# Quantising the scalers of the feed-forward weights at other places in the first batch of a decoder layer

**Profiler page.** How to read it: one execution, slowest core, us unless ns; L and a number is a source line. 1 busy time by engine, 2 the same in 40 slices (tenths; PEclk the granted TensorE clock), 3 DMA queues, 4 the chain that set the end, 5 groups by cost and what they waited for, 6 DMA issues and landing times.

```text
span 1095.9 us, 17718 instructions
## 1 busy us (share of the span) xinstructions
PE 1031.4 (94%) x6280; PEld 669.7 (61%) x6280; DVE 760.2 (69%) x1684; ACT 486.3 (44%) x587; POOL 432.4 (39%) x462
## 2 busy tenths in 40 slices
PE   8999999998899899999889999999999999999995
PEld 7555554554555454556456656655657888888884
DVE  7788759766856779558866986887776645463635
ACT  4444444654464555555753776585451212111110
POOL 3558666976498455222342324233265100000000
PEclk9899999999999999999999999999999999999998
DMA  6831577386645864647665576648636303010021
GB/s 233 229 102 30 140 190 193 94 235 176 176 123 144 228 175 124 167 105 165 165 149 147 138 185 166 160 127 189 142 69 220 103 1 116 1 45 33 1 77 39
DMA packets 92618, 145.17 MB, mean 132 GB/s; under 512 B 22506, under 2 KB 39794, under 8 KB 92274
## 3 DMA queue, kind: packets, MB, share of 16 engines
q1 hardware_dynamic: 83218, 116.49, 41.0%
q0 software_dynamic: 8000, 26.75, 8.5%
q10 hardware_dynamic: 1312, 0.79, 0.3%
HBM read 78.09 MB, written 23.73 MB: 93 GB/s over the span
## 4 chain that ended last, share of the span: by engine, by line
PE 65%; DVE 15%; DMA 7%; POOL 5%; issue 4%; ACT 3%; SPq 0%; DVEq 0%; ACTq 0%; POOLq 0%
PE att_pv L1054 11%; PE att_pv L1225 7%; PE att_scores L1225 7%; PE att_scores_T L1365 7%; PE att_scores_T L1027 7%; PE att_scores L993 6%; PE att_scores_T L979 5%; PE att_scores_T L981 5%; PE att_scores_T L980 5%; DMA att_nf_home<-nf_reciprocals 3%; DVE att_mx L1709 2%; DVE att_scores L1703 2%; DVE att_nf_zone L1863 2%; DMA att_q_stack<-att_m_rows 1%; PE att_scores_T L1176 1%
## 5 line engine op out<-in xcount | busy, mean ns | idle before, releaser
L1506 ACT ACTIVATE att_probs<-att_scores_T 128x1024 f32<-128x1024 f32 (+2 forms) x256 | 218.3, 883 | 154.5 <-PE att_scores_T L1027 150.7
L1054 PE MATMUL att_pv<-att_probs,att_v 128*32 128x512 f32 (+3 forms) x1024 | 213.7, 533 | 1.4 <-POOL att_probs L851 1.2
L1054 PE MATMUL att_pv<-att_probs,att_ones 128*32 128x512 f32 (+3 forms) x1024 | 213.6, 533 | 0.0
L1709 DVE TENSOR_REDUCE att_mx<-att_scores 128x1 f32<-128x512 f32 x248 | 159.0, 683 | 72.8 <-PE att_scores L993 71.6
L993 PE MATMUL att_scores<-att_k_stack,att_q_stack 96*128 96x256 f32 (+1 forms) x504 | 172.1, 407 | 11.3 <-DVE att_mx L1709 6.8
L1027 PE MATMUL att_scores_T<-att_q_stack,att_k_stack 97*128 97x512 f32 (+2 forms) x512 | 141.5, 387 | 15.1 <-DVE att_nf_zone L1877 4.7
L1703 DVE CUSTOM_DVE_ANT_0 att_scores<-att_scores,att_cmask 128x128 f32<-128x128 f32 (+3 forms) x256 | 120.9, 511 | 42.8 <-PE att_scores L993 41.0
L851 POOL TENSOR_SCALAR_AFFINE_SELECT att_probs<-att_probs 128x256 f32<-128x256 f32 x128 | 57.8, 452 | 219.5 <-ACT att_probs L1506 216.3
L993 PEld LDWEIGHTS att_scores<-att_k_stack,att_q_stack 96*128 96x128 f32 x504 | 91.2, 195 | 55.3 <-DVE att_mx L1709 22.9
L1027 PEld LDWEIGHTS att_scores_T<-att_q_stack,att_k_stack 97*128 97x128 f32 x512 | 87.2, 194 | 55.6 <-DVE att_nf_zone L1877 17.8
L1602 ACT ACTIVATE att_probs<-att_scores 128x512 f32<-128x512 f32 x44 | 26.2, 597 | 203.8 <-PE att_scores L1225 203.8
(11 more groups left out here) (262 smaller groups left out, 2096.9 us busy)
## 6 DMA issues: line engine op xcount, KB each, us to landing
att_q_stack<-att_q_hi SPq DMA_DIRECT2D x128, 128.0 KB, 3.3
att_probs<-nf_x SPq DMA_DIRECT2D x28, 352.0 KB, 3.6
att_nf_home<-nf_reciprocals POOLq DMA_DIRECT2D x48, 176.0 KB, 4.8
att_q_stack<-att_q_lo SPq DMA_DIRECT2D x64, 128.0 KB, 3.6
att_k_stack<-att_k_hi SPq DMA_DIRECT2D x64, 128.0 KB, 3.5
att_nf_home<-nf_x SPq DMA_DIRECT2D x20, 352.0 KB, 3.8
w_nf<-att_nf_zone SPq DMA_DIRECT2D x192, 22.0 KB, 2.6
att_k_stack<-att_k_hi SPq DMA_DIRECT2D x64, 64.0 KB, 3.7
```

The source lines that it names most:

```text
L1054: last = T.matmul(pv[HD * j:HD * j + HD, sums, q0:S], lhs, pr[:, at:at + S - q0], start=(t == 0), stop=(t == TT - 1))
L1506: A.activation(probs_of(b, r)[:, 1024 * h:1024 * h + w], bank[:, 0:w], ACT.Exp, scale=SCALE).then_inc(st_free, 1)
L1709: V.tensor_reduce(mx[:, p % 2, TT * r + t:TT * r + t + 1], sco[:, r, :], AX.X, ALU.max).then_inc(sc_free, 1)
```

**Old kernel.**

- median of 3 runs: 1099.31 us (1093.14 to 1099.64)
- the profiled execution, its own time: 1097.65 us
- span of its profile: 1095.9 us
- mean granted clock of TensorE: 0.98
- busy: TensorE, VectorE: 1031.4 us (94%), 760.2 us (69%)
- busy: ScalarE, GpSimd: 486.3 us (44%), 432.4 us (39%)
- chain that ended last: TensorE, VectorE, DMA, GpSimd: 65%, 15%, 7%, 5%

**Computes.**

```python
def nf4_quantize(w):
    blocks = w.reshape(-1).reshape(n_blocks, 64)
    scalers_1 = jnp.max(jnp.abs(blocks), axis=1)
    scaler_mean = scalers_1.mean()
    centered = scalers_1 - scaler_mean
    sb = centered.reshape(nsb, 64)
    s_absmax = jnp.max(jnp.abs(sb), axis=1, keepdims=True)
    qf = 256.0 / (2.0 * s_absmax)
    q_scalers = jnp.clip(jnp.round(sb * qf), -128, 127)
    scaled = blocks / scalers_1[:, None]
    idx = jnp.argmin(jnp.abs(scaled[:, None] - NF4), axis=-1)
...
deq_scalers = (q_scalers / qf[:, None]).astype(bfloat16) + scaler_mean
w = NF4[idx] * deq_scalers

x = layernorm(x + self_attention(x))
x = layernorm(x + cross_attention(x, ctx))
h = silu(x @ w1.T) * (x @ w2.T)
x = layernorm(x + h @ w3.T)
```

**Modification.** In program order:

- TensorE transposes the reciprocals in step (0, 5), between the second maxima and the third scores, and no longer at the end of (0, 4); ScalarE copies them accordingly, and the ring has the unit there.
- VectorE, step (0, 4): the sums and the reordering of the scalers stand behind the third maxima, no longer ahead of them; the reciprocals stand behind the fourth.
- VectorE, step (0, 5): the mean stands ahead of the fourth maxima, no longer behind them. The centring moves to step (0, 6).
- VectorE, step (0, 6): centring, scales and quantising stand ahead of `sums_of`; the last two stood behind it.
- SyncE, step (0, 5): the store of the reciprocals stands behind the stacks of pair (1, 0) and the scalers' load, no longer ahead of them.

```diff
@@ -178,6 +178,8 @@
             order += [("exp", b, p, 0), ("exp", b, p, 1)]
             if after(b, p, 1):
                 order.append(("rows", *after(b, p, 1)))
+            if (b, p) == (0, 5):
+                order.append(("rec",))
             if crossed(b) and p == 0:
                 order += [("raw", b, what) for what in values_of(b)]
             order += [("exp", b, p, 2), ("exp", b, p, 3)]
@@ -191,7 +193,7 @@
             else:
                 order += [("raw", b + 1, what) for what in made(b + 1, p)]
             if (b, p) == (0, 4):
-                order += [("sums",), ("rec",)]
+                order.append(("sums",))
             if (b, p) == (1, 0):
                 order.append(("dq",))
             if end is not None:
@@ -616,11 +618,6 @@
                     fresh = nxt and nxt[0] > b and nxt[1] == 0
                     if nxt and pairs(*nxt) >= SLOTS and not fresh:
                         load_stacks(*nxt)
-                    if (b, p) == (0, 5):
-                        sp.wait_ge(st_free, FREED["rec",])
-                        for w in range(NW):
-                            sp.dma_start(rec_dram[:, 5632 * w:5632 * w + 5632].rearrange("h (r c) -> h r c", c=P),
-                                         rec_t[:, P * w:P * w + P]).then_inc(rec_out, 16)
                     for u in rounds_of(b, p):
                         if u == 0:
                             load_rows4(u)
@@ -642,6 +639,11 @@
                         scalers_flat()
                     if (b, p) == (0, 5):
                         scalers_in()
+                    if (b, p) == (0, 5):
+                        sp.wait_ge(st_free, FREED["rec",])
+                        for w in range(NW):
+                            sp.dma_start(rec_dram[:, 5632 * w:5632 * w + 5632].rearrange("h (r c) -> h r c", c=P),
+                                         rec_t[:, P * w:P * w + P]).then_inc(rec_out, 16)
                     if (b, p) == (0, 6):
                         quantised_flat()
                     if (b, p) == (0, 7):
@@ -1279,6 +1281,9 @@
                         ffn_gate_ahead(p, 0)
                     if fore:
                         maxima(*fore, 1)
+                    if (b, p) == (0, 5):
+                        pe.wait_ge(rec_ok, 1)
+                        turn_scalers(("rec",), rec)
                     if crossed(b) and p == 0:
                         for half in range(2):
                             make(b, values_of(b), half)
@@ -1326,8 +1331,6 @@
                         bank = bank_for(("sums",))
                         pe.wait_ge(tot_ok, 1)
                         T.matmul(bank[:, 0:NW], onesq, tot, start=True, stop=True).then_inc(st_full, 1)
-                        pe.wait_ge(rec_ok, 1)
-                        turn_scalers(("rec",), rec)
                     if (b, p) == (1, 0):
                         pe.wait_ge(dqf_ok, NW)
                         turn_scalers(("dq",), dqf)
@@ -1542,6 +1545,8 @@
                     exponential(b, p, 1)
                     if turn1:
                         copy_rows(*turn1)
+                    if (b, p) == (0, 5):
+                        copy_scalers(("rec",), rec_t, NW * P)
                     if p % 2 == 0 and pairs(b, p) > 0:
                         copy_weighed(pairs(b, p) // 2 - 1)
                     if crossed(b) and p == 0:
@@ -1587,7 +1592,6 @@
                         evacuate(b + 1, what)
                     if (b, p) == (0, 4):
                         copy_scalers(("sums",), sumf, NW)
-                        copy_scalers(("rec",), rec_t, NW * P)
                     if (b, p) == (1, 0):
                         copy_scalers(("dq",), dq_t, NW * P)
             copy_weighed(pairs(NB, 0) // 2 - 1)
@@ -1966,13 +1970,12 @@
                         scale_rows(range(TT), TT - 1)
                     if quick and b > B and p == 5:
                         scale_rows(range(0, 2), TT - 1)
+                    if (b, p) == (0, 6):
+                        centre_scalers()
+                        scales_of_scalers()
+                        quantise_scalers()
                     if p % 2 == 0 and pairs(b, p) > 0:
                         sums_of(G)
-                    if (b, p) == (0, 4):
-                        rows_of_scalers()
-                    if (b, p) == (0, 6):
-                        scales_of_scalers()
-                        quantise_scalers()
 
                     beside = 0 < b < B - 1 and p == 6
                     if not beside:
@@ -1980,6 +1983,8 @@
                     if fore and not quick:
                         maxima(*fore, 2)
                         largest_behind(b, p, 2)
+                    if (b, p) == (0, 4):
+                        rows_of_scalers()
                     if (b, p) == (0, 0):
                         dve.wait_ge(q1_sum, 1)
                         V.tensor_copy(qh[:, 2:4, :], pvr[:, :, :]).then_inc(first_hi, 1)
@@ -1995,8 +2000,6 @@
                     if (b, p) == (NB - 1, 6):
 
                         spread(range(TT))
-                    if (b, p) == (0, 4):
-                        reciprocals()
                     if crossed(b + 1):
                         for what in made(b + 1, p)[:-1]:
                             cut_raw(b + 1, what)
@@ -2004,6 +2007,10 @@
                     if fore and early and not quick:
                         maxima(*fore, 3)
                         largest_behind(b, p, 3)
+                    if (b, p) == (0, 4):
+                        reciprocals()
+                    if (b, p) == (0, 5):
+                        mean_of_scalers()
                     if end is not None:
                         scale_rounded(end)
                     if (b, p) == (0, 7):
@@ -2011,9 +2018,6 @@
                     if fore and not early:
                         maxima(*fore, 3)
                         largest_behind(b, p, 3)
-                    if (b, p) == (0, 5):
-                        mean_of_scalers()
-                        centre_scalers()
                     for what in made(b + 1, p)[-1:]:
                         if crossed(b + 1):
                             cut_raw(b + 1, what)
```

**Effect.** New time over old: 0.997, so close to no change.

| | before | after |
|---|---|---|
| median of 20 runs each | 1096.33 us (1091.56 to 1102.68) | 1093.62 us (1089.70 to 1100.58) |
| ratio after to before | | 0.997, 95% interval 0.9955 to 0.9984 |
| span of the profiled execution | 1095.9 us | 1095.0 us |
| mean granted clock of TensorE | 0.98 | 0.985 |

The change takes 2.7 us off the median, and the interval leaves out 1; it stands for 1.8 to 4.9 us. Single executions of one kernel differ by some 11 us, so the profiled spans say little: that of after is only 0.9 us shorter.

What follows compares the result with a forecast made beforehand. TensorE was taken to set the pace, held up by VectorE in two places. Gains of 0.5 + 1.5 + 1.7 = 3.7 us, less 1 us, gave 2.7 us: from 1099.3 to 1096.5 us, range 1091 to 1101.5.

Steps and rivals of the forecast that it cites:

- The reciprocals' transpose: TensorE's transpose of the reciprocals, moved one step later: its 0.98 us wait for VectorE goes, about 0.5 us net.
- the ring of two banks: The reciprocals' transpose, now between scores in this ring, was estimated to give 0.5 us back to waits for ScalarE.
- The wait of 2.22 us: TensorE's wait for VectorE at the second maximum of the next batch's first pair: 2.22 becomes 0.7 us, gaining 1.5.
- The slow clock: TensorE's granted clock, averaging 0.72 for 6.00 us behind the second maximum's wait: the dip goes, gaining 1.7 us.
- The split between mean and centring: On VectorE, the mean ahead of the last maxima may delay them 0.7 us; centring and block maxima (1.9 us) move behind.
- The 1 us given back: Sums behind the quantising: GpSimd starts towards the first output projection some 2 us sooner, not 3.7; 1 us taken off.
- The mean's 2.11 us: The mean on VectorE, counted at 2.11 us among the operations ahead of the second maximum that TensorE waited for.
- a gap where VectorE idled 1.47 us: VectorE's idle time ahead of the last maxima, into which the mean moves, perhaps making those maxima 0.7 us late.

**Why the prediction was right.**

**The main cause.** The times below are counted from the first `att_rcp` reciprocal of step (0, 2), ahead of everything that was changed. In the first batch TensorE stood 2.22 us at its second product for the maxima of the next batch's first pair (the second maximum), because the mean and the centring of the scalers stood ahead of it on VectorE, and ran the 6 us behind that at a mean granted clock of 0.72 of 2.4 GHz, part of them thus at 1.2 GHz. The change took the wait away and the stretch ran at 1.00. With the 0.98 us of the reciprocals' transpose this put TensorE 4.72 us ahead at the third maximum (57.74 to 53.02 us); 2.77 us of it reached the first output projection, and the median fell by 2.7 us (1096.33 to 1093.62 us, ratio 0.997, interval 0.9955 to 0.9984). That interval stands for 1.8 to 4.9 us, so the likeness of 2.77 and 2.7 proves nothing. Moving the centring alone put TensorE 3.52 us ahead at the third maximum, moving the reciprocals alone 1.04 us; neither showed a gain in the whole time that was clear of the noise. The whole change with only the centring put back, which lacks the long wait and the slow clock, took 1091.52 us, against 1095.34 us with the reciprocals moved alone, which has both (ten executions each).

**The sum.** The prediction had 3.7 us won at this place and 1 us given back, 2.7 us in all. Measured were 4.7 us won and 2.0 us given back. The net was right by luck, because two sizes were off by the same 1 us.

- *The reciprocals' transpose* was to bring 0.98 us and to lose 0.5 us in the ring of two banks. The 0.98 us came, and the 0.5 us were not lost: with the reciprocals moved alone the third maximum was 1.04 us ahead.
- *The wait of 2.22 us* was to become 0.7 us. It became 0.45 us, at the first maximum and no longer at the second.
- *The slow clock*, 0.28 x 6.00 = 1.7 us, was to go, and it went. With the centring moved alone the third maximum came 3.52 us sooner while the wait shrank by 1.94 us, which leaves 1.58 us for the clock. These three are 0.98 + 1.77 + 1.7 = 4.45 of the 4.72 us.
- *The split between mean and centring* was read too finely. Both stood ahead of one wait and either was enough: with the centring put back alone, 0.26 us of the wait returned and the third maximum came 0.87 us later, and the projection was even earlier, 88.32 against 89.74 us. Why it was earlier stays open; TensorE waited 0.58 us less there for the row of maxima of the next batch and not at all for GpSimd.
- *The 1 us given back* was put on the softmax sums, which now come behind the quantising, so that GpSimd would start with some 2 us gained and not 3.7 us; of these 1.7 us the prediction took off 1 us. That step failed. GpSimd's division did start only 2.78 us sooner where TensorE was 4.72 us ahead, but its start did not set the projection. With the quantised scalers loaded in wide packets it started at the same time (57.40 against 57.39 us), and the projection came at 87.91 and not at 89.74 us. With the sums put ahead of the quantising again it started 0.67 us sooner, and the projection came later (90.40 us). What took the gain was a new wait of 1.16 us for the row of maxima of the next batch, and 0.54 us more of waiting for GpSimd at the projection. With the wide load the first was gone and the second was back to 0.6 us, and 4.60 us reached the projection. The prediction had no term for the row.

The last step of the working is off by 0.1 us as well: 1099.3 less 2.7 is 1096.6 us and not 1096.5 us.

**The mean's 2.11 us** were taken as work, which they were not. Moved, the same operation took 0.16 us and the copy behind it 2.29 us, and in both traces the long one ended with GpSimd's operation. Timeline of GpSimd, before and then after:

```profile
110.62 2.38 POOL L797 TENSOR_TENSOR att_turned<-att_turned,att_swapped 128x1024 f32<-128x1024 f32 x1
```

```profile
107.60 2.38 POOL L797 TENSOR_TENSOR att_swapped<-att_swapped,att_rope_tab 128x1024 f32<-128x1024 f32 x1
```

Before, the mean on VectorE started at 110.92 us and ended at 113.03 us, GpSimd's operation at 110.62 + 2.38 = 113.00 us. After, the copy started at 107.72 us and ended at 110.01 us, GpSimd's at 107.60 + 2.38 = 109.98 us. The Trainium skill, page "SBUF — State Buffer", section "Who interferes with whom", states that VectorE and GpSimd share a pair of ports which the first to issue holds for its whole instruction, that a cast or `tensor_scalar` of VectorE can need it, and that a `tensor_reduce` does not. Both traces agree: operations on three elements a partition last up to 2.3 us and end with GpSimd's, while the maxima's reductions keep some 0.65 us each, 2.62 us for four beside GpSimd and 1.29 us for two where it was idle (123.75 us in the trace before). The sum survived the error by luck, since the wait for GpSimd only changed its place, into a gap where VectorE idled 1.47 us.

**The absolute time.** 1096.5 us was predicted and 1093.62 us measured, inside 1091 to 1101.5 us. The difference is in the starting point: the median of the three first runs was 1099.31 us, that of twenty is 1096.33 us. The range holds both of these as well, so that the time fell inside it does not by itself tell a gain from none.

**What to carry to other kernels.**

Where several operations stand ahead of one wait, taking away as much as the wait is long brings most of it, and a second removal adds little; look at the clock of the stretch behind the wait as well, since here the slow clock cost some 1.7 us (0.28 x 6.00) beside 2.2 us for the wait itself. When one engine is pulled forward by more than the transfers around it, read again what each small, urgent transfer now stands behind. Follow the gain to a later point that all engines share, counted from a mark ahead of the change: one pair of profiles showed 4.72, 2.77 and, at the end, 1.4 us (1030.3 against 1028.9 us from the first `att_rcp` reciprocal of step (0, 2)), and only the median of 20 runs could say which stays.

**What the runs showed of the hardware.**

An operation of VectorE on three elements a partition lasted 2.11 to 2.31 us where it started beside an operation of GpSimd, and 0.16 to 0.17 us where it started between two of them. Reductions of 512 elements a partition were not lengthened: four took 2.62 us beside GpSimd, two took 1.29 us without. The centring on 88 x 384 elements took 1.22 to 1.71 us beside GpSimd, and 0.56 us in the kernels where it came later, while GpSimd only issued transfers.

TensorE's wait of 2.2 us was followed by a stretch of 6 us at a mean granted clock of 0.72 in two kernels, and one of 1.75 us, in the kernel with the centring alone, by the same. One of 1.40 us was not, nor was one of 2.5 us ahead of the first output projection, where the sums stood ahead of the quantising: the next 7 us there were at 1.00. Each of these is one trace. So the length of the wait alone does not tell whether the clock falls.

The load of the quantised scalers, 66 KB in small packets, kept the DMA engines at 0.86 to 0.95 busy with 25 to 54 GB/s for 2 us. With the wide load the same 2 us showed 0.46 and 0.81 busy and 55 and 188 GB/s.
